# P5 of layer two by inner products; residual and biases summed by ScalarE and accumulating transfers

## What was changed

P5 is split into seven inner products as P6, P7, P3 and P4 are. Its operand sums are made on GpSimd in layer one (one more `inner_sums`), stored and loaded in pieces, and VectorE makes its four sums per group (`inner_all(b, "P5")`); its takes (`take_both`) add each bank to two quarters. The scratch for operand sums alternates over five products. A quarter of `xo` now starts as bv times `rr`, written by ScalarE (`begin`), and GpSimd's queue issues two transfers that accumulate into it: x, and b2 broadcast. VectorE's `bias` and GpSimd's additions of b2 are gone, and so are the plain loads of x. Some small tiles move into r3 to make room.

```diff
-TWO = ("P6", "P7", "P3", "P4")
+TWO = ("P6", "P7", "P5", "P3", "P4")
...
+    opn["P5"] = [r2[:, 0:512].bitcast(FP8), r2[:, 512:1024].bitcast(FP8), r3[:, 2048:2560].bitcast(FP8)]
...
-    QUARTERS = ((0, 0), (0, 1), (1, 1), (1, 0))
+    QUARTERS = ((0, 0), (1, 1), (0, 1), (1, 0))
...
+    made = [(b, k) for b in range(NG) for k in ("P6", "P7", "P5", "P3", "P4")]
+
+    def made_in(b, k):
+        return scr[made.index((b, k)) % 2]
...
                 sp.wait_ge(v_o, taken(R, which))
                 sp.dma_start(x_quarter(out_h, b, i, j), xoq(i, j)).then_inc(d_oq[2 * i + j], 16)
-                if b + 1 < NG:
-                    sp.wait_ge(d_oq[2 * i + j], 16 * (b + 1))
-                    load_xo(b + 1, i, j)
...
+        def add_x(b, i, j):
+            n = 2 * i + j
+            gp.wait_ge(a_x, 4 * b + QUARTERS.index((i, j)) + 1)
+            gp.dma_start(xoq(i, j), x_quarter(x_h, b, i, j), accum_op=ALU.add).then_inc(d_xq[n], 16)
+
         def add_b2(b, i, j):
-            gp.wait_ge(d_xq[2 * i + j], 16 * (b + 1))
-            t = xoq(i, j)
-            for r in range(2):
-                for c in (0, 256):
-                    k = gp.tensor_tensor(t[:, r, c:c + 256], t[:, r, c:c + 256],
-                                         b2b[:, j * 512 + c:j * 512 + c + 256], ALU.add)
-            k.then_inc(p_b, 1)
+            n = 2 * i + j
+            gp.wait_ge(d_xq[n], 32 * b + 16)
+            gp.dma_start(xoq(i, j), b2_h.ap()[:, j * 512:(j + 1) * 512].unsqueeze(1).to_broadcast([128, 2, 512]),
+                         accum_op=ALU.add).then_inc(d_xq[n], 16)
 
         def add_run(b, R, i, j):
             gp.wait_ge(v_o, taken(R, "B"))
-            gp.wait_ge(v_b, 4 * b + QUARTERS.index((i, j)) + 1)
+            gp.wait_ge(d_xq[2 * i + j], 32 * (b + 1))
...
-        gp.wait_ge(d_bb, 32)
+        add_x(0, 0, 0)
         add_b2(0, 0, 0)
+        add_x(0, 1, 1)
         for b in range(NG):
+            add_x(b, 0, 1)
+            add_b2(b, 1, 1)
+            add_x(b, 1, 0)
             add_b2(b, 0, 1)
-            add_b2(b, 1, 1)
+            add_b2(b, 1, 0)
+            if b + 1 < NG:
+                add_x(b + 1, 0, 0)
             add_run(b, rnd(b, "P6"), 0, 1)
-            add_b2(b, 1, 0)
+            if b + 1 < NG:
+                add_b2(b + 1, 0, 0)
             add_run(b, rnd(b, "P7"), 1, 1)
             add_run(b, rnd(b, "P7"), 1, 0)
             if b + 1 < NG:
-                add_b2(b + 1, 0, 0)
+                add_x(b + 1, 1, 1)
...
+        def take_both(b, which):
+
+            R = rnd(b, "P5")
+            v.wait_ge(pe_o, stepped[R, {"A": "2", "E": "5", "D": "4", "CB": "v"}[which]])
+            v.wait_ge(v_o, took[R, which] - 1)
+            if which == "A":
+                v.wait_ge(p_u, 3 * b + 2)
+            if which in "AD":
+                x = bank(obank(R, which), 256).unsqueeze(1).to_broadcast([128, 2, 256])
+                t = xo[:, :, "AD".index(which), 512:768]
+            elif which == "E":
+                x = bank(obank(R, "E"), 256).unsqueeze(1).unsqueeze(1).to_broadcast([128, 2, 2, 256])
+                t = xo[:, :, :, 768:1024]
...
+            v.tensor_tensor(t, t, x, ALU.add).then_inc(v_o, 1)
...
             sum4(b)
-            bias(b, 0, 1)
-            take(b, "P6", "A")
...
+            for which in ("A", "E", "D", "CB"):
+                take(b, "P6", which)
+            inner_all(b, "P5")
+            for which in ("A", "E", "D", "CB"):
+                take(b, "P7", which)
             inner_all(b, "P3")
-            bias(b, 1, 1)
...
+            for which in ("A", "E", "D", "CB"):
+                take_both(b, which)
             inner_all(b, "P4")
...
+        def begin(b, i, j):
+
+            if b == NG:
+                return
+            if b > 0:
+                a.wait_ge(d_oq[2 * i + j], 16 * b)
+            for r in range(2):
+                q = 4 * order2[b] + 2 * i + r
+                k = a.activation(xo[:, i, r, j * 512:(j + 1) * 512], bvb[:, j * 512:(j + 1) * 512], AF.Copy,
+                                 scale=rr[:, q:q + 1])
+            k.then_inc(a_x, 1)
+
         for b in range(NG):
             keep_first(b, 0)
...
+            begin(b, 0, 1)
+            begin(b, 1, 0)
             keep_first(b, 1)
             for step in "167":
                 fork(b, "P6", step)
...
             fork(b, "P7", "7")
+            begin(b + 1, 0, 0)
+            fork(b, "P5", "1")
             load_h(b + 1, "A22", "P7", "v")
+            fork(b, "P5", "6")
+            fork(b, "P5", "7")
             fork(b, "P3", "1")
...
             fork(b, "P4", "7")
+            begin(b + 1, 1, 1)
```

More of the change, by code:

```diff
@@ L97, in build_program @@
     r2 = sb("r2", [128, 9216], F32)
-    r3 = sb("r3", [128, 2304], F32)
+    r3 = sb("r3", [128, 2560], F32)
     b1l = sb("b1l", [128, 32], F32)
@@ L114, in build_program @@
     mrow = sb("mrow", [128, 32], F32)
-    zrow = sb("zrow", [128, 32], F32)
-    rz = sb("rz", [128, 32], F32)
+    zrow = r3[:, 2528:2560]
+    rz = r3[:, 2496:2528]
     thr = sb("thr", [128, 4], F32)
-    acc = sb("acc", [128, 64], F32)
+    acc = r3[:, 2432:2496]
     csum = sb("csum", [128, 2], F32)
-    ones = sb("ones_sb", [128, 128], F32)
+    ones = r3[:, 2304:2432]
     wq = w1s[:, 0:16384].bitcast(BF16)
@@ L170, in build_program @@
            "P4": xnt[:, 8192:11264].bitcast(FP8)}
+    opn = {k: [t[:, m * 2048:(m + 1) * 2048] for m in range(3)] for k, t in opn.items()}
+    opn["P5"] = [r2[:, 0:512].bitcast(FP8), r2[:, 512:1024].bitcast(FP8), r3[:, 2048:2560].bitcast(FP8)]
     opv = {"P1": r2[:, 3072:4096].bitcast(F16), "P2": r2[:, 6144:7168].bitcast(F16), "P6": r2[:, 7168:8192].bitcast(F16),
@@ L250, in build_program @@
     a_r = sem("a_r")
+    a_x = sem("a_x")
     v_own = sem("v_own")
@@ L266, in build_program @@
     v_o = sem("v_o")
-    v_b = sem("v_b")
     v_s = sem("v_s")
@@ L275, in build_program @@
     v_k = sem("v_k")
-    p_b = sem("p_b")
     p_u = sem("p_u")
@@ L451, in eighths @@
         return t11, t12, t21, t22
-    inner = ("P6", "P7", "P3", "P4")
+    inner = ("P6", "P7", "P3", "P4", "P5")
     source = {"P6": w2t2, "P7": w2qs[0, 1], "P3": w2qs[1, 1], "P4": w2t4, "P5": w2t1}
@@ L520, in before, with x_quarter @@
         return None
-    QUARTERS = ((0, 0), (0, 1), (1, 1), (1, 0))
+    QUARTERS = ((0, 0), (1, 1), (0, 1), (1, 0))
+    def x_quarter(t, b, i, j):
+        q = 4 * order2[b] + 2 * i
+        return t.ap()[q * 128:(q + 2) * 128, j * 512:(j + 1) * 512].rearrange("(r p) c -> p r c", p=128)
     def xoq(i, j):
@@ L533, in build_program, with made_before @@
                 forks[R, k] = len(forks) + 1
+    made = [(b, k) for b in range(NG) for k in ("P6", "P7", "P5", "P3", "P4")]
+    def made_in(b, k):
+        return scr[made.index((b, k)) % 2]
+    def made_before(b, k):
+        m = made.index((b, k)) - 2
+        return made[m] if m >= 0 else None
     sums = []
@@ L540, in build_program @@
         sums += [(b, "P7.1"), (b, "P7.2"), (b, "P7.4"), (b, "P7.3"), (b, "S4")]
-        sums += [(b, k + "." + i) for k in ("P3", "P4") for i in "1243"]
+        sums += [(b, k + "." + i) for k in ("P5", "P3", "P4") for i in "1243"]
         sums += [(b + 1, "S3")] if b + 1 < NG else []
@@ L648, in load_op, with load_opv, load_rest @@
                 sp.dma_start(opq[k], wb_h.ap()[m * 128:(m + 1) * 128, 0:8192]).then_inc(d_op[k], 16)
-            if k in TWO:
-                m = stored[k]
-                sp.dma_start(opn[k], wb_h.ap()[m * 128:(m + 1) * 128, 8192:14336]).then_inc(d_op[k], 16)
+                if k == "P5":
+                    sp.dma_start(opn[k][2], wb_h.ap()[m * 128:(m + 1) * 128, 12288:14336]).then_inc(d_op[k], 16)
+                else:
+                    for n in range(3):
+                        sp.dma_start(opn[k][n], wb_h.ap()[m * 128:(m + 1) * 128, 8192 + n * 2048:10240 + n * 2048]
+                                     ).then_inc(d_op[k], 16)
+            if k != "P5":
+                load_opv(k)
+        def load_opv(k):
             m = int(k[1]) - 1
             sp.dma_start(opv[k], wvb_h.ap()[m * 128:(m + 1) * 128, :]).then_inc(d_op[k], 16)
+        def load_rest():
+            m = stored["P5"]
+            sp.wait_ge(v_c, 2 * NR)
+            for n in range(2):
+                sp.dma_start(opn["P5"][n], wb_h.ap()[m * 128:(m + 1) * 128, 8192 + n * 2048:10240 + n * 2048]
+                             ).then_inc(d_op["P5"], 16)
+            load_opv("P5")
         begun = 0
@@ L675, in sync_prog @@
                 if (i, v) == (13, 0):
-                    sp.wait_ge(d_wb, 16 * 9)
+                    sp.wait_ge(d_wb, 16 * 10)
                     sp.wait_ge(d_wvb, 16 * 7)
-                    for k in ("P1", "P2", "P6"):
+                    for k in ("P1", "P2", "P6", "P5"):
                         load_op(k)
@@ L687, in sync_prog @@
                                      ).then_inc(d_hq[slot(0, which)], 16)
[L690 to L695, removed]
         sp.wait_ge(pe_f, 7 * NR)
```

(98 more changed lines are left out.)

7 lines of the change are left out of this document (3 added, 4 removed).

## The program it belongs to

```python
xn = _layernorm(x)                          # x: 16 x 4096 x 1024, float32
Q, K, V = xn @ Wq + bq, xn @ Wk + bk, xn @ Wv + bv
S_ = jnp.tril(einsum('bqd,bkd->bqk', Q, K)) / sqrt(1024)
A = softmax(S_, axis=2)
attn = einsum('bqk,bql->bql', A, V)         # V's own row times the row sum of A
h = gelu(xn @ ternary(W1).T + b1)           # 4096 wide
ffn = h @ ternary(W2).T + b2
out = x + attn + ffn
```

## Where the time went without the edit

| | |
|---|---|
| time, median of 3 runs | 2471.0 us (2469.85 to 2471.64) |
| profiled execution | 2470.06 us; span of its slowest core 2468.5 us |
| PE busy | 2436.3 us (99%) |
| PE weight loads (overlap PE) | 1668.0 us (68%) |
| VectorE (DVE) busy | 1811.2 us (73%) |
| ScalarE (ACT) busy | 952.9 us (39%) |
| GpSimd (POOL) busy | 853.3 us (35%) |
| GpSimd additions into xo, L843 / L853 | 277.6 us x256 / 184.5 us x192 |
| granted TensorE clock, by core | 0.998 to 1.000 |

### Profiler output for the unedited kernel

One profiled execution on the slowest core, in us unless ns is written; L12 is line 12 of the kernel. 1 busy time (PEld: TensorE's weight loads), 2 busy tenths in 40 slices (PEclk: granted clock), 3 DMA queues, 4 the chain that ended last, 5 costly groups with the idle time before them and its releaser, 6 DMA issues.

```text
span 2468.5 us, 49722 instructions; the slowest of 8 cores (2456.6 to 2468.5 us)
## 1 busy us (share of the span) xinstructions
PE 2436.3 (99%) x17248; PEld 1668.0 (68%) x17248; DVE 1811.2 (73%) x2457; ACT 952.9 (39%) x2261; POOL 853.3 (35%) x769
## 2 busy tenths in 40 slices
PE   7999999999999999999999999899999999999999
PEld 3544444444444888888888888666667766667766
DVE  4766887788687576776777655787888888787776
ACT  4666665444444555555555555001001010001000
POOL 1011120001120465445553110545554455555444
PEclk9999999999999999999999999999999999999999
DMA  9688986656443576888997761955444454455552
GB/s 282 191 225 223 256 221 177 171 156 158 119 121 122 142 169 163 201 222 203 212 248 183 192 201 50 303 161 170 161 154 154 163 178 161 160 169 175 165 176 75
DMA packets 200052, 440.22 MB, mean 178 GB/s; under 512 B 54352, under 2 KB 67168, under 8 KB 187008
## 3 DMA queue, kind: packets, MB, share of 16 engines
q1 hardware_dynamic: 134752, 270.73, 39.3%
q0 software_dynamic: 23584, 85.56, 12.4%
q10 hardware_dynamic: 41472, 80.75, 10.2%
HBM read 282.29 MB, written 146.31 MB: 174 GB/s over the span
## 4 chain that ended last, share of the span: by engine, by line
PE 96%; DMA 2%; DVE 1%; issue 1%; ACT 0%; POOL 0%; ACTq 0%; SPq 0%; DVEq 0%; POOLq 0%
PE ps L1621 30%; PE ps L1514 18%; PE ps L1760 15%; PE ps L1669 13%; PE ps L1501 9%; PE ps L1764 4%; PE ps L1676 3%; PE ps L1611 2%; PE ps L1520 1%; DMA w2s<-wkt 1%; DMA xnt<-xv 1%; PE ps L1478 0%; DMA w1s<-bv_r 0%; POOL w1s L843 0%; ACTq L1315 0%
## 5 line engine op out<-in xcount | busy, mean ns | idle before, releaser
L1621 PE MATMUL ps<-xnt,w1s 128*128 128x256 bf16 (+1 forms) x3840 | 478.2, 273 | 0.6 <-DVE ps L1059 0.5
L1514 PE MATMUL ps<-xnt,r 128*128 128x512 bf16 (+3 forms) x2304 | 460.9, 361 | 0.0
L1405 ACT ACTIVATE r<-ps,b1l 128x256 f16<-128x256 f32 x896 | 350.4, 480 | 203.0 <-DVE ps L1063 203.0
L1059 DVE COPY ps<-ps 128x512 f32<-128x512 f32 x360 | 250.4, 698 | 242.6 <-PE ps L1621 241.2
L1621 PEld LDWEIGHTS ps<-xnt,w1s 128*128 128x128 fp8e4 x3840 | 375.0, 98 | 46.0 <-issue 2.2
L843 POOL TENSOR_TENSOR w1s<-w1s 128x256 f32<-128x256 f32 x256 | 277.6, 1116 | 319.2 <-DMA w1s<-x 232.0
L1514 PEld LDWEIGHTS ps<-xnt,r 128*128 128x128 bf16 x2304 | 219.7, 98 | 234.1
L1621 PE MATMUL ps<-xnt,w2s 128*128 128x256 f16 (+1 forms) x2880 | 373.2, 273 | 0.5 <-DVE ps L1059 0.5
L1669 PE MATMUL ps<-r,xnt 128*128 128x512 fp8e4 x1536 | 348.7, 380 | 5.4 <-DMA xnt<-xv 5.4
L1424 ACT ACTIVATE ps<-ps 128x256 f32<-128x256 f32 x192 | 70.8, 369 | 659.8 <-PE ps L1760 408.0
L1621 PEld LDWEIGHTS ps<-xnt,w2s 128*128 128x128 fp8e4 x2880 | 281.7, 98 | 33.6 <-issue 1.0
(11 more groups left out here) (146 smaller groups left out, 2952.5 us busy)
## 6 DMA issues: line engine op xcount, KB each, us to landing
hs<-r SPq DMA_DIRECT2D x60, 1024.0 KB, 10.7
xnt<-hs ACTq DMA_DIRECT2D x60, 1024.0 KB, 6.0
w1s<-x SPq DMA_DIRECT2D x64, 512.0 KB, 4.5
out<-w1s SPq DMA_DIRECT2D x64, 512.0 KB, 4.1
r<-x SPq DMA_DIRECT2D x61, 512.0 KB, 8.5
w2s<-w1t POOLq DMA_DIRECT2D x32, 512.0 KB, 8.4
xs<-xnt SPq DMA_DIRECT2D x16, 1024.0 KB, 6.3
w2s<-w2t POOLq DMA_DIRECT2D x32, 512.0 KB, 6.0
```

The costliest lines, as they stand in the source:

```text
L1059: v.tensor_copy(bank(fbank(R, dst)), bank(fbank(R, src))).then_inc(v_k, 1)
L1405: a.activation(h_place(i, t, g, h), w, AF.Gelu, bias=b1l[:, t + 16 * g:t + 16 * g + 1]).then_inc(a_g, 1)
L1514: m = t.matmul(b, qt[:, o:o + 128], xnt[:, c * 4096 + j * 512:c * 4096 + j * 512 + w], start=j == 0, stop=j == NJ - 1)
L1621: k = t.matmul(bank(fbank(R, which))[:, q * 256:(q + 1) * 256], w[:, j, f * 128:(f + 1) * 128], x[:, j, :], start=fresh and q == 0 and j = ...
```

## On the chip

Run time went up by 4.9%.

The kernel got slower: 2593.1 us against 2470.9 us, ratio 1.049 (95% interval 1.0441 to 1.0540). The forecast was 2460 us.

The account below looks back on a forecast made before the run. The prediction took TensorE to bound layer two: 12.3 us saved on P5 over 16 groups, less 1 to 2 us of waits in all, gave 2460 us from 2470.9, range 2456 to 2486 us.

Parts of the forecast that it names:

- TensorE's saving of 0.77 us per group: Layer two, P5: seven inner products and four value parts cost 7.85 us against 8.62 in two strips; 12.3 us over 16 groups.
- VectorE, GpSimd and ScalarE have time to spare by their sums: Layer two: VectorE loses about 2 us per group, GpSimd sixteen additions, ScalarE gains about 6 us; none comes near the limit.
- The sum for GpSimd: Layer two, per group: GpSimd, busy about 29 of every 58 us before, loses sixteen additions of 1.12 us.
- The slack after P7's step 7: P7's step 7 through both additions and two takes: 12 to 15 us against 14 until P3; 1 to 2 us lost in all.
- The rival: Layer two, bank E: accumulating transfers land in 8 us or more, 32 us of waits against 12.3 saved, about 2490; slower 0.25.

## Looking back

### Why the prediction was wrong

The main cause of the 122 us is the order of GpSimd's queue. Its additions of `run`, on which VectorE's takes and then TensorE's banks depend, stand behind transfers that wait for ScalarE to begin the next group's quarter and, for b2, for the transfer of x to land. Reordering that one queue, with the same transfers and arithmetic, took the time from 2593 us to about 2523. In the change's own order the additions also came to lie beside VectorE's sums for P3, which lasted up to 6.7 us in place of 0.69 us beside them (35 us of TensorE's waits). Leaving the b2 transfers out, which takes away the wait for x and their load on the transfer engines, took it from 2593 to 2500 us in the change's own order; with ScalarE's and GpSimd's queues reordered as well, the time was 2469 us, and nothing was left of the loss. The new residual path with P5 left whole took 2562 us, and P5's split with the old residual path 2479, so the path brings most of the loss (92 us), the split alone 8, and 22 come only with both.

**TensorE's saving of 0.77 us per group, 12.3 us in all: right for a group without a wait.** Such groups follow at 56.6 us where they were 57.3, in the kernels with both queues reordered, with b2 in place, left out or replaced by different rows. The 12.3 us did not show in their times, as their first group stayed longer (71.1 us at best against 63.2).

**VectorE, GpSimd and ScalarE have time to spare by their sums: right for this kernel, and no protection.** VectorE's busy time fell from 1811 to 1746 us and GpSimd's from 853 to 702, while the time rose. The sum for GpSimd, sixteen additions less per group, left a term out: issuing the 128 transfers keeps it busy for 1.2 to 1.3 us each, 160 us in all. Its busy time in layer two fell by 169 us, where the additions of b2 alone had taken 278. With P5 split and the residual path left as it was, VectorE's queue did become the limit ahead of P3, and that kernel took 2479 us: the split alone, too, uses up its saving.

**The slack after P7's step 7 is about nil and costs 1 to 2 us in all: this is the step that failed.** The prediction set 12 to 15 us, from P7's step 7 through GpSimd's additions and two takes, against 14 us until P3 needs the bank. It named the path rightly and made it too short: 16.6 us were measured where it was shortest among the later groups in which TensorE waited at its end, and 20.0 where it was longest, against 14.1 us of other work. In the path of 16.6 us, x took 6.4 us to land, where the plain load before had taken 4.5 at the median.

The longer paths hold something that the prediction did not have. In 11 of the 16 groups (6 to 12 by core) one of VectorE's sums for P3, which mostly takes 0.69 us, lasted 6.0 to 6.7 us. It began within half a microsecond of the start of GpSimd's two additions for P7 and ended 0.56 us after their end every time, and P5's takes stand behind it in VectorE's queue. TensorE stood still ahead of or inside P3 for 2.3 to 4.1 us in each of these groups, 35 us in all, and for 0.7 to 0.9 us in the later groups without it. With GpSimd's queue reordered these waits were gone. That the additions hold the sum up is read from the two engines' times; no run changed it by itself.

The sum also priced a slack of nil as if it were paid once, where a shortfall in such a loop is paid in every group. And this wait was one of three. The addition after P6, on the same queue, makes P7's takes late, so that P5 waits 1.7 to 1.9 us in every later group; without the b2 transfers the wait stayed, and a group took 2.0 us more than with both queues reordered. X's second strip waits for a store behind `begin` (10.5 us in the chain from P4's last matmul to the strip), for 12.4 us of TensorE's time in all. Later groups came to 63.9 us, 7.3 more than the 56.6 that TensorE's work needs. Part of that is the clock: in layer two TensorE was busy for 20 us more than before, with less work, at a granted clock of 0.96 where it had been 1.00.

**The rival, transfers landing in 8 us or more and TensorE waiting 2 us per group, about 2490 us: right in kind, a sixth of the size (19 us slower, where 122 were measured).** Transfers of x landed in 6.9 us at the median and b2's in 9.4, where the plain load had taken 4.5. The rival left out that the second transfer, b2's, slows others too: with both queues reordered the chain still held a load of xv that took 14.9 us, and the time was about 2519 us; without the b2 transfers it was 2469.

**The start of layer two: left out of the sum.** The first group took 95.1 us against 63.2. The x transfers of group 0 now follow `begin`, share the start with the operand loads and are followed by b2's. From 1540 to 1600 us the transfer engines were nearly full before as well (DMA share 0.96, now 1.00), but TensorE was busy for 36.0 us of the 60 where it had been for 53.2. With the b2 transfers reading 256 different rows in place of one, the first group took 78.8 us in the same order, and without them 74.8.

**The range, 2456 to 2486 us, was too narrow for a slack read as nil.** An estimate of 12 to 15 us against 14 us of other work is uncertain by some microseconds in each of 16 groups, and the upper end left room for only one or two.

The Trainium skill bears on the failed step. Its page "PSUM — Partial Sum Buffer", section "Engine vs sequencer instructions", says that the queues of ScalarE, VectorE and GpSimd are strictly first in, first out. The trace agrees: GpSimd stood 156.8 us in all in waits for x to land ahead of its b2 transfers, with its additions of `run` behind them in the queue. The Trainium skill's page "DMA: Bandwidth & Descriptors", section "Issuing engines are not separate DMA queues", says that transfers run on the same 16 engines whoever issues them. The traces are in line with it: with both queues reordered, loads of h from ScalarE's queue landed in 8.8 us, and in 7.4 when only the source of GpSimd's b2 transfers was changed.

What stays open: why transfers of x from GpSimd's queue land later than SyncE's did, accumulating or not (6.0 to 7.6 us against 4.5), what holds VectorE's sum while GpSimd adds, and how the 93 us that leaving the b2 transfers out gave back divide between the wait for x and their load on the engines. The two are not additive: letting the b2 transfers read different rows gave 15 us in the change's own order and 35 to 40 with both queues reordered.

### What to carry to other kernels

When work is moved onto a queue, draw the queue in its order and follow each wait in it to the first instruction that the bottleneck engine needs; a sum of busy times says nothing about it. Put what the bottleneck waits for ahead of whatever waits for something far away, and price a missing microsecond in a repeated loop by the number of repeats. Replacing an addition by a transfer buys idle engine time with a landing time, and it can pay only if nothing that the bottleneck waits for stands behind that landing in the same queue. Where two engines' operations come to lie beside each other by the new order, look at their lengths in the timeline too, as one can last many times as long.

### What the runs showed of the hardware that was not expected

- Reading one row of 2 KB 256 times was slower than reading 256 different rows: 10.1 against 7.3 us to landing for 512 KB, with both queues reordered and the same queue, bytes and destination (9.4 against 7.0 in the change's own order); it was 9.2 us without accumulation. Only the source was changed, so the source is to blame; that it is the repetition, and not where b2 lies in memory, was not shown apart.
- A VectorE sum of two 16-bit inputs that runs beside GpSimd's additions can last as long as they do: 6.0 to 6.7 us in place of 0.69 us, 11 times in the changed kernel, each time beside eight of GpSimd's operations in a row (5.89 us). It did not happen each time that the two met: in another group the same sums took 0.96 to 1.21 us.
- Leaving the accumulation out moved the time by nothing that can be measured (ratio 1.0223 without, 1.0160 to 1.0286; 1.0200 with, 1.0129 to 1.0270).
- A wait can cost more than its length, as TensorE can come back at a lower granted clock. In the changed kernel (busy time by stretch, around a wait that ends at 2002.13 us):

```profile
1996.00:2002.00 6.00, 1.99 (x19) 1.54 (x16) 5.79 (x5) 0.37 (x1) 2.79 (x5) 0.85 1.04 185
2002.00:2008.00 6.00, 5.87 (x33) 4.28 (x34) 5.45 (x8) 0.74 (x2) 0.00 (x0) 0.58 0.53 201
```

Two rows of the chain (start us, us, what):

```profile
1972.52 3.49 PE ps L1787 x32
...
2002.13 6.02 PE ps L1787 x32
```

The 32 matmuls after that wait of 4.13 us took 6.02 us where 32 others took 3.49: 2.5 us on top of the wait. After the wait of 0.71 us, at 1938.63 us, 32 took 3.65. TensorE was busy for 1.99 of the 6 us before, in which the granted clock began to fall (0.85); 0.58 is a mean of the two levels, mostly 1.2 GHz.
